# First ids loaded first, and weight setup placed between the steps of the first group's attention

### What does this kernel compute?

```python
h = W.T[x]; h[x == 0] = 0
h = h + attn(layernorm(h), w_qkv, b_qkv, w_out, b_out)          # 12 heads of 16
x = layernorm(h)                                                # input of the block
z = ln(x, ln1_g, ln1_b)
x = x + attn(z, in_w.T, in_b, out_w.T, out_b)
x = x + gelu(x @ mlp_w1 + mlp_b1) @ mlp_w2 + mlp_b2             # 192 -> 768 -> 192
xm = ln(x, ln2_g, ln2_b)
comb = top-2 softmax gates of (xm @ gate_w.T + gate_b), 4 wide
x = x + sum_e comb[e] * (gelu(xm @ exp_w1[e] + exp_b1[e]) @ exp_w2[e] + exp_b2[e])
out = h + x
```

### What was edited?

The ids of group 0 are loaded by the first DMA. Pieces 0 to 3 are split ahead of everything else; pieces 4 to 7 behind the first normalisation; pieces 8 to 11 (the second layer's query, key and value weights) behind the four `prob` steps of layer 0; the first feed-forward matrix and the gate behind `back` and the second `out` step of layer 0; the eight expert pieces behind the four `peak` and four `prob` steps of layer 1. The folds on TensorE go to the same places, the small loads get semaphores of their own, and `ready` is raised behind the first layer's bias.

```diff
         wide_pieces(wv[0], v_w[0])
         wide_pieces(wout[0], out_w[0])
         wide_pieces(wout[1], out_w[1])
-        wide_pieces(w1[0], mlp_w1)
         wide_pieces(wqk[1], qk_w[1], g1c, "qk")
         wide_pieces(wv[1], v_w[1], g1c, "v")
+        wide_pieces(w1[0], mlp_w1)
         wide_pieces(wgate, gate_w, g2c, "gate")
         for e in range(NEXP):
             wide_pieces(w1[1 + e], exp_w1[e], g2c, e)
         folds = [i for i, p in enumerate(pieces) if p[3] is not None]
-        n_small = QK * 2 + 2 + 2 * 4 + 2 * 2 + 1 + 1 + 1 + 2
+        FIRST = 4
+        ATT_PIECES = 12
+        att_folds = [i for i in folds if i < ATT_PIECES]
+        n_att_small = 2 * 2 + 1 + 2 * 2
+        n_ff_small = 2 + 2 * 2 + 1 + 3
+
+
+        SETUP = {("norm", 0, 0): [("front_bias", 0)], ("qk", 0, 2): [("att_small", 0)]}
+        for i in range(FIRST, 8):
+            SETUP.setdefault(("norm", 0, 0), []).append(("piece", i))
+        for i in range(8, ATT_PIECES):
+            SETUP.setdefault(("prob", 0, i - 8), []).append(("piece", i))
+        SETUP[("prob", 0, 3)].append(("att_bias", 0))
+        SETUP[("back", 0, 0)] = [("piece", ATT_PIECES), ("piece", ATT_PIECES + 1)]
+        SETUP[("out", 0, 1)] = [("piece", ATT_PIECES + 2), ("piece", ATT_PIECES + 3)]
+        for n in range(2 * NEXP):
+            SETUP.setdefault((("peak", "prob")[n // T], 1, n % T), []).append(("piece", ATT_PIECES + 4 + n))
+        SETUP[("back", 1, 0)] = [("ff_bias", 0)]
...
-            for i in range(STAGES):
+            sp.dma_start(idx[:, :], x_ids[:, bass.ds(0, T)]).then_inc(idx_in, 16)
+            for i in range(FIRST):
                 load_piece(i)
             sp.wait_ge(const_ready, 1)
             for L in range(2):
                 for c in range(QK):
-                    small(qkb[L][:, c:c + 1], qk_b[L][c * P:(c + 1) * P].rearrange("(p a) -> p a", a=1))
+                    small(qkb[L][:, c:c + 1], qk_b[L][c * P:(c + 1) * P].rearrange("(p a) -> p a", a=1), qk_bias_in)
+            for i in range(FIRST, STAGES):
+                load_piece(i)
...
+            for i in range(STAGES, ATT_PIECES):
+                sp.wait_ge(split_done, i + 1 - STAGES)
+                load_piece(i)
...
+            for i in range(ATT_PIECES, len(pieces)):
                 sp.wait_ge(split_done, i + 1 - STAGES)
                 load_piece(i)
...
-            load_idx(0)
             load_idx(1)
...
-        def drive(attention, feed_forward, order):
+        def drive(attention, feed_forward, order, setup=None):
 
             a = iter([(g,) + step for g in range(groups) for step in ATT])
             u = iter([(g,) + step for g in range(groups) for step in UPS])
             d = iter([(g,) + step for g in range(groups) for step in DOWNS])
             for _ in range(len(ATT) + AHEAD):
-                attention(*next(a))
+                step = next(a)
+                attention(*step)
+                if setup and step[0] == 0:
+                    for job in SETUP.get(step[1:], ()):
+                        setup(*job)
...
+            def setup(what, i):
+                if what == "att_small":
+                    pool.wait_ge(small_in, 16 * n_att_small)
+
+            drive(attention, feed_forward, POOL_ORDER, setup)
...
-            for i, (kind, w, src, gain, job) in enumerate(pieces):
+            def split_piece(i):
+                kind, w, src, gain, job = pieces[i]
                 s = stage[i % STAGES]
-                if i == folds[0]:
-                    dve.wait_ge(const_ready, 1)
-                    dve.wait_ge(small_in, 16 * n_small)
+                if i == ATT_PIECES:
+                    dve.wait_ge(ff_small_in, 16 * n_ff_small)
                 dve.wait_ge(stage_in[i % STAGES], count_in(i))
...
+            def parts_of_bias(L):
+                link(dve.tensor_scalar(qb[L][:, :], qkb[L][:, :], front[:, 0:1], None, ALU.mult))
+                link(dve.tensor_scalar(kb[L][:, :], qkb[L][:, :], back[:, 0:1], None, ALU.mult))
+                return dve.tensor_tensor(out=kb[L][:, :], in0=kb[L][:, :], in1=minus[:, :], op=ALU.add)
+
+            def setup(what, i):
+                if what == "piece":
+                    split_piece(i)
+                elif what == "front_bias":
+                    dve.wait_ge(qk_bias_in, 16 * 2 * QK)
+                    parts_of_bias(0).then_inc(ready, 1)
+                    dve.wait_ge(ready, 1)
+                elif what == "att_small":
+                    dve.wait_ge(small_in, 16 * n_att_small)
+                elif what == "att_bias":
+                    for half in range(2):
+                        src = U[half]
+                        link(dve.tensor_tensor(out=qkb[1][:, :], in0=src[:, 24:24 + QK], in1=qkb[1][:, :], op=ALU.add))
+                        link(dve.tensor_tensor(out=vb[1][:, :], in0=src[:, 64:64 + E], in1=vb[1][:, :], op=ALU.add))
+                    parts_of_bias(1).then_inc(att_bias_ready, 1)
+                    dve.wait_ge(att_bias_ready, 1)
+                else:
+                    for half in range(2):
+                        src = U[half]
+                        ex = src[:, 0:NEXP * MH].rearrange("p (e m) -> p e m", e=NEXP)
+                        link(dve.tensor_tensor(out=b1[:, 1:NB, :], in0=ex, in1=b1[:, 1:NB, :], op=ALU.add))
+                        link(dve.tensor_tensor(out=gb[:, :], in0=src[:, 32:32 + NEXP], in1=gb[:, :], op=ALU.add))
+                    dve.tensor_copy(lmx[:, :], g2c[:, 0:1].to_broadcast([P, T])).then_inc(ff_ready, 1)
+                    dve.wait_ge(ff_ready, 1)
+
+            dve.wait_ge(const_ready, 1)
             link(dve.tensor_reduce(minus[:, :], first[:, :, :], AX.X, ALU.add))
             link(dve.tensor_reduce(front[:, 0:1], front[:, :], AX.X, ALU.add))
             link(dve.tensor_scalar(back[:, :], front[:, 0:1], -1.0, 1.0, ALU.mult, ALU.add))
-            for L in range(2):
-                link(dve.tensor_scalar(qb[L][:, :], qkb[L][:, :], front[:, 0:1], None, ALU.mult))
-                link(dve.tensor_scalar(kb[L][:, :], qkb[L][:, :], back[:, 0:1], None, ALU.mult))
-                link(dve.tensor_tensor(out=kb[L][:, :], in0=kb[L][:, :], in1=minus[:, :], op=ALU.add))
-
-            dve.tensor_copy(lmx[:, :], g1c[:, 0:1].to_broadcast([P, T])).then_inc(ready, 1)
+            for i in range(FIRST):
+                split_piece(i)
 
...
             pe.wait_ge(const_ready, 1)
-            pe.wait_ge(small_in, 16 * n_small)
-            for i in folds:
+
+            def setup(what, i):
+                if what == "att_bias":
+                    pe.wait_ge(att_bias_ready, 1)
+                if what == "ff_bias":
+                    pe.wait_ge(ff_ready, 1)
+                if what == "piece" and i in folds:
+                    fold_bias(i)
+
+            def fold_bias(i):
                 kind, w, src, gain, job = pieces[i]
                 s = stage[i % STAGES]
+                if i == folds[0]:
+                    pe.wait_ge(small_in, 16 * n_att_small)
+                if i == ATT_PIECES + 2:
+                    pe.wait_ge(ff_small_in, 16 * n_ff_small)
                 pe.wait_ge(stage_in[i % STAGES], count_in(i))
...
                 mm.then_inc(folded, 1)
-            pe.wait_ge(ready, 1)
```

More of the change, by code:

```diff
@@ L195, in tower @@
         small_in = sem("small_in")
+        qk_bias_in = sem("qk_bias_in")
+        ff_small_in = sem("ff_small_in")
         STAGES = 8
@@ L206, in tower @@
         ready = sem("ready")
+        att_bias_ready = sem("att_bias_ready")
+        ff_ready = sem("ff_ready")
         idx_in = sem("idx_in", 16)
@@ L292, in tower, with small @@
         folds = [i for i, p in enumerate(pieces) if p[3] is not None]
-        n_small = QK * 2 + 2 + 2 * 4 + 2 * 2 + 1 + 1 + 1 + 2
+        FIRST = 4
[14 more added lines that the diff above has]
+        SETUP[("back", 1, 0)] = [("ff_bias", 0)]
         @block.sync
         def _(sp):
-            def small(dst, src):
-                sp.dma_start(dst, src).then_inc(small_in, 16)
+            def small(dst, src, signal=small_in):
+                sp.dma_start(dst, src).then_inc(signal, 16)
             def load_piece(i):
@@ L324, in _ @@
                 small(ob[L][:], out_b[L].partition_broadcast(P))
[L325 to L332, removed]
+            for t, v in ((g1c, ln1_g), (b1c, ln1_b)):
+                small(t[:, 0:1], v[0:P].rearrange("(p a) -> p a", a=1))
+                small(t[0:EB, 1:2], v[P:E].rearrange("(p a) -> p a", a=1))
+            small(g1c[EB:P, 1:2], ln1_g[P:E].rearrange("(p a) -> p a", a=1))
+            for i in range(STAGES, ATT_PIECES):
+                sp.wait_ge(split_done, i + 1 - STAGES)
+                load_piece(i)
+            for t, v in ((g2c, ln2_g), (b2c, ln2_b)):
+                small(t[:, 0:1], v[0:P].rearrange("(p a) -> p a", a=1), ff_small_in)
+                small(t[0:EB, 1:2], v[P:E].rearrange("(p a) -> p a", a=1), ff_small_in)
+            small(g2c[EB:P, 1:2], ln2_g[P:E].rearrange("(p a) -> p a", a=1), ff_small_in)
```

(15 more changed lines are left out.)

### What did one profiled run look like?

How to read it: one execution, slowest core, us unless ns; L and a number is a source line. 1 busy time by engine, 2 the same in 40 slices (tenths; PEclk the granted TensorE clock), 3 DMA queues, 4 the chain that set the end, 5 groups by cost and what they waited for, 6 DMA issues and landing times.

```text
span 4293.3 us, 89457 instructions
## 1 busy us (share of the span) xinstructions
PE 4126.5 (96%) x37620; PEld 3508.5 (82%) x37620; DVE 2063.8 (48%) x4784; ACT 1965.3 (46%) x2522; POOL 964.0 (22%) x887
## 2 busy tenths in 40 slices
PE   4799999999999999999999999999999999999998
PEld 4688888888888888888888888888888888888887
DVE  4445545445445445445445445445445455445451
ACT  1245444444454444454444444444444444444442
POOL 1121222122222122222122222122222122221211
PEclk8699999999999999999999999999999999999999
DMA  3000000000000000000000000000000000000000
GB/s 92 5 9 2 9 9 9 8 9 1 9 9 9 9 9 1 9 9 9 9 8 2 9 9 9 9 7 3 9 9 9 9 5 5 9 9 9 9 3 6
DMA packets 40367, 40.33 MB, mean 9 GB/s; under 512 B 12064, under 2 KB 36512, under 8 KB 39968
## 3 DMA queue, kind: packets, MB, share of 16 engines
q1 hardware_dynamic: 33824, 22.03, 1.9%
q0 software_dynamic: 6144, 12.59, 1.1%
HBM read 22.02 MB, written 12.58 MB: 8 GB/s over the span
## 4 chain that ended last, share of the span: by engine, by line
PE 76%; issue 10%; POOL 6%; DVE 5%; DMA 2%; SPq 0%; ACT 0%; POOLq 0%; DVEq 0%; ACTq 0%
PE db L1036 24%; PE att L965 5%; PE att L943 5%; PE u L868 5%; PE ob L977 5%; PE u L869 4%; PE u L875 4%; PE u L872 4%; PE u L878 4%; DMA emb<-in_table,idx 2%; PE ob L983 2%; POOL emb L434 2%; POOL r L465 1%; PE att L895 1%; PE ob L953 1%
## 5 line engine op out<-in xcount | busy, mean ns | idle before, releaser
L1036 PE MATMUL db<-w,hid 128*128 128x192 f32 x7680 | 1400.8, 332 | 41.7 <-DVE xf L764 33.0
L1036 PEld LDWEIGHTS db<-w,hid 128*128 128x128 f32 x7680 | 1238.1, 190 | 127.5 <-DVE xf L764 52.2
L565 ACT ACTIVATE hid<-u,b 128x512 f32<-128x512 f32 x960 | 646.4, 689 | 906.4 <-PE u L878 622.3
L708 DVE TENSOR_REDUCE top<-att 128x12 f32<-128x1536 f32 x256 | 450.0, 1758 | 238.6 <-PE att L943 230.2
L540 ACT ACTIVATE prob<-att 128x1536 f32<-128x1536 f32 x256 | 371.5, 1451 | 352.2 <-PE att L965 351.2
L868 PE MATMUL u<-fa,w_both 128*128 128x512 f32 x960 | 438.0, 456 | 11.7 <-ACT fa L555 10.2
L502 POOL TENSOR_TENSOR xf<-xf,eb 128x192 f32<-128x192 f32 x128 | 75.6, 591 | 1413.3 <-DVE xf L771 1413.3
L771 DVE SCALAR_TENSOR_TENSOR xf<-db,comb,xf 128x192 f32<-128x192 f32 x512 | 211.2, 413 | 368.7 <-PE db L1036 368.4
L872 PE MATMUL u<-fa,w_both 128*128 128x512 f32 x960 | 383.2, 399 | 0.0
L878 PE MATMUL u<-fa,w_tail 128*128 128x512 f32 x960 | 382.7, 399 | 0.0
L869 PE MATMUL u<-fa,w_both 128*128 128x512 f32 x960 | 381.0, 397 | 0.0
(11 more groups left out here) (187 smaller groups left out, 6562.3 us busy)
## 6 DMA issues: line engine op xcount, KB each, us to landing
out<-xf SPq DMA_DIRECT2D x128, 96.0 KB, 1.6
w<-in_exp_w SPq DMA_DIRECT2D x4, 576.0 KB, 9.7
emb<-in_table,idx POOLq DMA_INDIRECT x128
hid<-in_exp_w SPq DMA_DIRECT2D x4, 384.0 KB, 4.3
hid<-in_exp_w SPq DMA_DIRECT2D x8, 192.0 KB, 4.0
w<-in_mlp_w SPq DMA_DIRECT2D x1, 576.0 KB, 7.6
idx<-in_ids SPq DMA_DIRECT2D x32, 2.0 KB, 1.6
hid<-in_qk_w SPq DMA_DIRECT2D x2, 192.0 KB, 5.4
```

Of the source, the lines that this page charges most:

```text
L565: act.activation(hid[:, b % 2, i, :], U[u % 2][:, :], ACT.Gelu, bias=b1[:, b, i:i + 1]).then_inc(gelu_done, 1)
L708: dve.tensor_reduce(top[:, i % 2, :].rearrange("p (j r) -> p j r", j=J)[:, :, D:D + C], A[:, :, 0:CW].rearrange("p j (c n) -> p j c n", c= ...
L1036: mm = pe.matmul(dst, hid[:, b % 2, m, tok], w2[b][:, m, :], start=(m == 0), stop=(m == MH - 1))
```

### How long did it take before?

| | before |
|---|---|
| median of three runs | 4286.69 us |
| the profiled execution's own time | 4295.07 us |
| its span in the profile | 4293.3 us |
| TensorE (PE) busy | 4126.5 us, 96% |
| TensorE weight load (PEld) busy | 3508.5 us, 82% |
| VectorE (DVE) busy | 2063.8 us, 48% |
| ScalarE (ACT) busy | 1965.3 us, 46% |
| GpSimd (POOL) busy | 964.0 us, 22% |
| mean granted TensorE clock | 0.988 |

### What was expected?

TensorE, busy 96% of the span, sets the end; a serial prologue up to the hand-over at 182.6 us shifts everything after it. 51 us removed less 30 given back is 21: 4286.7 - 21 = 4266 us, within 4252 to 4278.

### Did it help?

The edit hardly moved the run time (-0.46%).

| | before | after |
|---|---|---|
| median | 4286.44 us (6 runs, 4284.59 to 4287.87) | 4266.23 us (6 runs, 4265.81 to 4267.98) |
| ratio after / before, 95% interval | | 0.9954 (0.9941 to 0.9967) |
| profiled execution: own time, span | 4295.07, 4293.3 us | 4265.89, 4264.1 us |
| first normalised embeddings start | 68.75 us | 16.01 us |
| hand-over to the feed-forward | 182.60 us | 156.91 us |

The kernel became 20.2 us faster. The page of the kernel after: busy times, and the granted clock in 40 slices.

What follows compares the result with a forecast made beforehand.

Steps and rivals of the forecast that it cites:

- What is removed: a wait of the gather, 51 us: Start of the kernel: ids arrive before the constants, so the gather stops waiting and normalisation starts near 17.7 us, 51 us earlier.
- The expert folds give back 20 us: First group's attention: eight folds cost 12 us at full clock, 31 us at half; 20 us was taken.
- The rest gives back some 10 us: Prologue: second layer's query, key, value pieces and bias wait some 6 us; feed-forward, gate and other bias work some 4 us.
- The raised busy share of TensorE would keep the clock up: Attention stretch: folds make TensorE busier, so their cost was put at 20 us, between 12 at full and 31 at half clock.
- The shift reaches the end whole: Steady loop after the hand-over: same instructions in the same order, so the 21 us gain should arrive at the end undiminished.

### Why was the prediction right, and which step of it was not?

The prediction was 4266 us within 4252 to 4278; measured were 4266.23 us, 0.9954 of the time before. The main cause of the 20 us is that the attention of the first group starts 51 to 53 us earlier, since it no longer stands behind the setup of the second layer's and the feed-forward's weights, and gives back 27 to 33 us, mostly because that setup now stands inside it. Each pair of figures comes from two profiles of the kernel before: a first that took 4295.07 us, 8.6 us above the median, and a second, more typical one (4288.03 us). In what follows the hand-over is the point at which TensorE goes from this attention to the feed-forward; a fold is the product of a raw weight piece with a layer norm's bias on TensorE; peak and prob steps are the two sets of four attention steps between which the pieces of the four experts were put.

- **What is removed: a wait of the gather, 51 us.** The size was right: the first normalisation starts at 16.0 us, and at 68.75 and 67.4 us in two profiles of the kernel before. The reason as put, that the ids arrive sooner, was half of it. With only the ids loaded first the gather began at 5.5 us and the kernel took 4288.3 us, no change, because VectorE worked on the setup until 63 us. With the setup moved and the ids loaded behind twelve pieces the kernel took 4285.3 us, 0.9994 of the time before. Two chains, the ids with the gather and the setup, ended together near 64 us. Shortening the first alone changes nothing. Moving the second out of the way while the gather starts at 21.6 us brings the first normalisation from 67.4 to 33.6 us, and the moved work takes that back: the hand-over is at 174.2 us instead of 175.7. Both are needed.
- **The expert folds give back 20 us: mis-sized, and for a wrong reason.** The prediction took 2.65 us for one piece as the price at full clock, from a row with a granted clock of 1.00, and up to 5 us at half. In the chain, at a granted clock of 0.50, a fold took 2.72 us, and the next product began 2.65 us behind its start; 2.65 us was the half-clock price already. The first expert fold of the kernel after, in a stretch with a granted clock of 1.00, took 1.50 us; that the row of the kernel before said 1.00 as well was wrong by its own instructions, as the last section shows. The stretches of the peak and prob steps grew by 4.0 + 12.45 = 16.4 us, and with the folds left out the hand-over came 15.0 us earlier. The mechanism stood as described for the most part: behind a prob step little is hidden (12.45 us for four pieces), behind a peak step most of a fold is (4.0 us for four). The fourth peak step is the exception with 3.3 us; without the folds it still grew by 1.6 us, through VectorE's splitting.
- **The rest gives back some 10 us.** By the starts of the same steps in both timelines it was 10.6 us, the 27.0 us between the two gains (52.7 at the normalisation, 25.7 at the hand-over) less 16.4: 5.1 us around the query, key and value pieces of layer 1, of which 3.07 us are one wait of TensorE for the second layer's bias; 2.3 us ahead of the first peak step; and 3.2 us in the others.
- **The raised busy share of TensorE would keep the clock up.** It did not: the first of the eight folds ran at 1.00, but from 100 to 140 us, where six of them stand and TensorE is busy for 17 of 20 us, the granted clock was 0.50 throughout. Over the whole attention the mean was 0.62, against 0.63 and 0.67 before.
- **The shift reaches the end whole.** It held through the loop: in the first pair of profiles the store of every group comes 25.9 to 26.7 us earlier, from the first (276.85 instead of 302.77 us) to the thirtieth (4025.80 instead of 4052.51 us). Against the more typical second profile of the kernel before it is 18.75 us at the hand-over, and 3.4 us are won behind it, 2.5 of them in the last 100 us, where a shorter part ran at half clock (mean 0.96 instead of 0.93). That looks like luck: the last part, in the same code, took 99.1 us in one of the changed kernel's variants (ids loaded late) and 101.6 us in another (no expert folds), as in the kernel before. That the two profiles before differ by 6.9 us at the hand-over, with the same instructions, says how far such a prologue can be foretold at all.

So the total is nearer than its terms deserve. The folds were put 4 to 5 us too high. Against the typical profile the attention lost about as much, 5.6 us by which the kernel before, at a mean clock of 0.67 instead of 0.63, had been quicker through the same matmuls, and the part behind the hand-over brought 3.4 us that the prediction had not counted. These errors cancel by luck. The step that failed is the price of a fold and the clock that it was read at; had 5 us been right, the prediction's own sum (31 us for the eight folds instead of 20) would have come out near 4277 us.

### What carries over to other kernels?

Before work is moved off a start-up chain, list every chain that ends at the same instant: here two did, and loading the ids first was worth nothing while the setup stood where it was. Side work goes where its engine waits for another one anyway (a fold behind a peak step cost 1 us on average, behind a prob step up to 3.5 us with what hung on it), and it pays to look for such a place for every piece. Two profiles of the same kernel say how much of a difference in a start-up stretch is the clock's.

### What did the runs show of the hardware?

**At the start the clock column and the instructions disagree.** The windows of the kernel before ahead of and behind 77.5 us both say 1.00:

```profile
60.00:77.00 17.00, 6.24 (x18) 4.73 (x19) 9.40 (x37) 4.23 (x6) 4.23 (x5) 1.00 0.05 14
78.00:81.00 3.00, 2.98 (x24) 2.68 (x22) 1.45 (x5) 2.24 (x4) 0.00 (x0) 1.00 0.00 0
```

but the same instruction, on its timeline, says otherwise:

```profile
73.61 0.63 PE L872 MATMUL att<-xa,wqk_both 128*128 128x512 f32 x1
...
77.92 0.39 PE L872 MATMUL att<-xa,wqk_both 128*128 128x512 f32 x1
```

0.63 us is what it takes where the column says 0.50 later on, and 0.39 to 0.40 us where it says 1.00. TensorE had done nothing until 31 us; by these durations, and by the folds from 36.67 us on at the 2.65 us that they also take at 0.50, it ran at 1.2 GHz from there to about 77.5 us, whatever the column says. In the second profile of the same kernel this instruction was down to 0.40 us by 74.4 us already. The Trainium skill, "TensorE: Matmul & The Clock Gate", section "What's actually happening", says that the throttled state is the default one and that activity ends it; the lower clock of the first instructions here agrees. A price that is taken from a stretch is to be checked against an instruction of known length beside it.

**An operation of three columns took 1.81 us.** On the timeline of the kernel after, at the bias of the first layer:

```profile
17.69 1.81 POOL L495 TENSOR_TENSOR r<-emb,ob 128x768 f32<-128x768 f32 x1 [1.71 <-DMA g1c<-in_ln_g]
17.70 1.81 DVE L652 TENSOR_TENSOR kb<-kb,minus 128x3 f32<-128x3 f32 x1
...
19.55 0.42 ACT L581 ACTIVATE nx<-nx 128x256 f32<-128x256 f32 x1 [0.92 <-DVE kb L652]
...
22.78 0.79 PE L934 MATMUL att<-xa,wqk_both 128*128 128x512 f32 x1 [0.80 <-DVE xa L735]
```

The same operation took 0.16 us in the kernel before. Here it started 0.01 us behind a large addition of GpSimd and ended with it. ScalarE stood waiting for it, and VectorE came 1.65 us later to its splits and to the correction of `xa`, for which TensorE then waited again. An estimate from these rows: some 1.65 of the 2.3 us that the first stretch gave back. It is no accident of one execution. With the ids behind twelve pieces the neighbouring operation was caught instead, 0.23 us before and 1.81 us here:

```profile
35.00 1.81 POOL L495 TENSOR_TENSOR r<-emb,ob 128x768 f32<-128x768 f32 x1 [1.43 <-DVE nx L701]
35.02 1.81 DVE L651 TENSOR_SCALAR kb<-qkb,back 128x3 f32<-128x3 f32 x1
```

The Trainium skill, "SBUF — State Buffer", section "Who interferes with whom", says that a VectorE instruction with two inputs in SBUF contends with a GpSimd instruction that reads SBUF, and that whoever comes first holds the shared ports for its whole instruction; the first pair of rows agrees, as both operations end within 0.01 us of each other. The second pair shows the same wait for an operation with one tile and one column of scalars as inputs. A run with the addition held back until `ready` was not made, so what it would bring at the end is open.
